# Staged query and key parts: one transfer per product of parts, and expert offsets read inside the expert loop

### What does this kernel compute?

```python
# layer 0, narrow attention
scores = einsum('bhqd,bhkd->bhqk', q, k) / sqrt(16)     # causal
vals, idx = top_k(scores, 32)                           # softmax over these alone
# layer 1, second narrow attention: plain causal softmax of q k^T / sqrt(16)
# layer 1, experts
rw, sel = top_k(softmax(xf @ router_w), 2)
h = gelu(einsum('nc,ecf->enf', xf, w1e))
y = (einsum('enf,efc->nec', h, w2e)[sel] * rw).sum()
```

### What was edited?

`staged` issues twelve transfers where it issued six: each of the six products gets its own transfer of 16 destination rows for each side, with a plain source. The semaphore counts grow from 96 to 192. In `moe`, TensorE reads three expert offsets ahead of the route stage, and the other twenty one by one at the top of the loop's turns, three tiles ahead of their use.

```diff
-RUNS = (((0, 3, 0, True), (48, 2, 1, True), (80, 1, 2, True)),
-        ((0, 3, 0, False), (48, 2, 0, False), (80, 1, 0, False)))
...
-                        pe.wait_ge(s["st%d" % (dh % 2)], (b * 4 + dh // 2 + 1) * 96)
+                        pe.wait_ge(s["st%d" % (dh % 2)], (b * 4 + dh // 2 + 1) * 192)
...
-                        pe.wait_ge(s["st%d" % g], (b + 1) * 96)
+                        pe.wait_ge(s["st%d" % g], (b + 1) * 192)
...
-                first = [pe.value_load(expert_u[0:1, j:j + 1], min_val=0, max_val=(E - 1) * SM.WCOLS)
-                         for j in range(SM.TILES)]
+                first = {}
+                def expert_of(j):
+                    first[j] = pe.value_load(expert_u[0:1, j:j + 1], min_val=0, max_val=(E - 1) * SM.WCOLS)
+                for j in range(3):
+                    expert_of(j)
...
                 for j in range(SM.TILES):
+                    if j + 3 < SM.TILES:
+                        expert_of(j + 3)
...
                 for side in range(2):
-                    for row, n, first, repeats in RUNS[side]:
-                        if repeats:
-                            src = dram[side, first, g, :, h0:h1, :].unsqueeze(0)\
-                                .to_broadcast([n, 16, h1 - h0, N])
-                        else:
-                            src = dram[side, first:first + n, g, :, h0:h1, :]
-                        sp.dma_start(dst[row:row + 16 * n, side, :, :], src).then_inc(done, 16)
+                    for t, term in enumerate(TERMS):
+                        sp.dma_start(dst[16 * t:16 * t + 16, side, :, :], dram[side, term[side], g, :, h0:h1, :])\
+                          .then_inc(done, 16)
```

### What does the profiler show before the change?

How to read it: one execution, slowest core, us unless ns; L and a number is a source line. 1 busy time by engine, 2 the same in 40 slices (tenths; PEclk the granted TensorE clock), 3 DMA queues, 4 the chain that set the end, 5 groups by cost and what they waited for, 6 DMA issues and landing times. The chain is left out here.

```text
span 6107.6 us, 83052 instructions
## 1 busy us (share of the span) xinstructions
PE 4512.7 (74%) x30341; PEld 2897.9 (47%) x30341; DVE 4110.7 (67%) x8455; ACT 2746.5 (45%) x6035; POOL 1905.5 (31%) x1563
## 2 busy tenths in 40 slices
PE   4444478888676858888677658988777577998676
PEld 2333345656333544666433444666533454666334
DVE  5999957777885656777786656877787655223530
ACT  2334315665343623666344541666445350553333
POOL 2555512343323421343322430343333440000001
PEclk7665689999787979999888879999878788999788
DMA  3000000000102020000202120000021111000212
GB/s 120 11 11 25 1 21 27 15 15 11 51 17 88 30 83 24 12 13 9 55 22 68 41 80 33 12 13 12 15 61 34 63 41 38 12 10 13 56 60 72
DMA packets 106730, 213.54 MB, mean 35 GB/s; under 512 B 19128, under 2 KB 64032, under 8 KB 102952
## 3 DMA queue, kind: packets, MB, share of 16 engines
q1 hardware_dynamic: 98136, 190.91, 9.9%
q0 software_dynamic: 6144, 16.79, 0.9%
q10 hardware_dynamic: 2048, 0.53, 0.0%
HBM read 154.38 MB, written 49.73 MB: 33 GB/s over the span
## 5 line engine op out<-in xcount | busy, mean ns | idle before, releaser
L1497 DVE MAX8 vals<-work 128x8 f32<-128x128 f32 (+7 forms) x1536 | 1080.6, 743 | 0.4
L1866 POOL TENSOR_SCALAR keep<-ssb,vals 128x128 bf16<-128x128 f32 (+7 forms) x512 | 876.5, 1724 | 0.0
L470 PE MATMUL ring<-ident,pr 128*128 128x128 f32 x2304 | 487.7, 333 | 488.3 <-POOL pr L1871 439.4
L1511 DVE MATCH_REPLACE8 work<-vals,work 128x128 f32<-128x128 f32 (+7 forms) x1024 | 750.9, 739 | 0.0
L1853 POOL TENSOR_TENSOR pool_step<-ones 128x2 f32<-128x2 f32 x256 | 50.0, 195 | 2242.8 <-DVE vals L1497 2242.1
L577 PE MATMUL pA<-SC 128*128 128x512 f32 (+3 forms) x1536 | 625.0, 517 | 140.9 <-ACT SC L1206 116.0
L1871 POOL TENSOR_TENSOR pr<-keep,pr 128x128 f32<-128x128 bf16 (+7 forms) x512 | 648.2, 1289 | 0.0
L470 PEld LDWEIGHTS ring<-ident,pr 128*128 128x128 f32 x2304 | 334.6, 170 | 642.6 <-POOL pr L1871 466.7
L1145 ACT ACTIVATE prT<-ring 128x512 f32<-128x512 f32 (+1 forms) x768 | 380.4, 496 | 541.1 <-PE ring L470 533.0
L1626 DVE TENSOR_REDUCE nmax<-pA 128x1 f32<-128x1024 f32 (+7 forms) x512 | 382.5, 750 | 258.5 <-PE pA L578 247.4
L1497 DVE MAX8 vals<-ssb 128x8 f32<-128x128 f32 (+7 forms) x512 | 362.9, 750 | 282.9 <-ACT ssb L1133 266.5
(11 more groups left out here) (224 smaller groups left out, 8270.5 us busy)
## 6 DMA issues: line engine op xcount, KB each, us to landing
SC<-in_w SPq DMA_DIRECT2D x64, 512.0 KB, 8.2
parts<-SC SPq DMA_DIRECT2D x72, 256.0 KB, 2.4
SC<-in_wqkv SPq DMA_DIRECT2D x32, 384.0 KB, 2.9
stage<-parts SPq DMA_DIRECT2D x64, 192.0 KB
rows_out<-SC SPq DMA_DIRECT2D x92, 128.0 KB, 1.7
SC<-rows_in SPq DMA_DIRECT2D x20, 512.0 KB, 3.9
SC<-parts SPq DMA_DIRECT2D x24, 384.0 KB
stage<-parts SPq DMA_DIRECT2D x64, 128.0 KB
```

What stands on the lines that cost most here:

```text
L470: mm = pe.transpose(r[:, blk % 4 * P:blk % 4 * P + P], pr0[:, p % 2, blk * P:blk * P + P], ident[:, :])
L1497: m = v.max(vals0[:, y, i, 8 * n:8 * n + 8], src[:, lo:hi])
L1511: done[i] = cht.mark(v.match_replace(out=work0[:, lo:hi], in_to_replace=vals0[:, y, i, 8 * n:8 * n + 8], in_values=src[:, lo:hi], imm_valu ...
L1866: pool.tensor_scalar(keep0[:, lo:hi], ssb0[:, p % 2, lo:hi], vals0[:, p % 2, i, TOPK - 1:TOPK], None, ALU.is_ge).then_inc(s["k"], 1)
```

### How fast was the old version?

| | before |
|---|---|
| time, median of 3 runs | 6109.72 us (6103.54 to 6121.14) |
| the profiled execution's own time | 6109.4 us |
| its span in the trace | 6107.6 us |
| mean granted TensorE clock | 0.855 |
| PE busy | 4512.7 us (74%) |
| DVE busy | 4110.7 us (67%) |
| ACT busy | 2746.5 us (45%) |
| POOL busy | 1905.5 us (31%) |
| DMA | 213.54 MB, mean 35 GB/s |

### Faster or slower?

The kernel needs nearly the same time, 0.37% less.

| | before | after |
|---|---|---|
| time, median of 10 runs | 6109.19 us (6099.55 to 6121.75) | 6089.07 us (6076.89 to 6099.36) |
| ratio, 95% interval | | 0.9963 (0.9951 to 0.9976) |
| the profiled execution's own time | 6109.4 us | 6095.92 us |
| its span | 6107.6 us | 6094.1 us |
| mean granted TensorE clock | 0.855 | 0.853 |

The change makes the kernel 0.37% faster, about 20 us by the medians; 44 us were forecast.

A forecast was written before the change was run, and what follows sets the result against it. The prediction took the path to run through SyncE's queue and TensorE's own register reads. Its terms summed as 26 + 8 + 3 + 27 - 20 = 44 us gained, so 6066 us, range 6035 to 6096 us.

The forecast's parts named there:

- 26 us for the rows of maxima in the last sequence: Last sequence: with staging spread, maxima land near 5717 instead of 5743, saving 26 of the 30.2 us TensorE waits.
- The reading of the DMA view: Staging, last sequence: peaks are one product's 16-row transfers over all engines; the plateau is two or three products' on two or three.
- The estimate of 20 us for the staging: Last sequence: 24 transfers of 16 rows each should be done about 20 us after the first issue.
- 8 us for the first staging: First top-k attention: waits 20.3 us for staging; half as much lies before it and goes faster, gaining 8 us.
- 3 us for the maxima in the other three sequences: Other three sequences: waits for maxima total 17 us beside a busy VectorE; 3 us taken as gain.
- 27 us for the shorter stall of register reads: Ahead of the route stage, three sequences: three reads instead of 23 gain 9 us each, 27 us, though scatters hold top-k work.
- 20 us for the reads in the loop: Loop of `moe`: twenty reads cost up to 16 us per sequence, partly hidden behind queued matmuls; 5 each, 20 us lost.
- The strongest way to the other side: Staging and loop: 16-row transfers don't spread, reads fully exposed, 64 us against 27 gained: about 6150 us; slower had chance 0.04.

### Why the forecast of 44 us held in sign and range and came out at half the size

The main cause of the 20 us: the staging of the second narrow attention no longer keeps the rows of maxima waiting in the last sequence. With the transfers alone changed the kernel was 41 us faster (ratio 0.9932, interval 0.9913 to 0.9951); with the reads alone changed it was 7 us slower (1.0012, 1.0001 to 1.0022). The measured change is the first less what the reads cost. The two parts don't add up to the microsecond: 41 less 7 is 34 us, and the whole change gave 20 us, and 24 us when it was run again; the scatter of the granted clock, below, is as large as the 10 to 14 us that are missing.

- **26 us for the rows of maxima in the last sequence: right.** TensorE's longest wait for them fell from 30.2 to 4.9 us, and the stretch of the last sequence from the load of the output weights to the second group's rows of maxima lasts 118 us in the profile of every kernel that has the new transfers there, 145 us before, and 141 us with the reads alone changed, so up to 4 us of the difference are scatter. The reading of the DMA view was right too: before, three engines of sixteen worked between the peaks (share 0.19, 60 GB/s) and two in the mean while TensorE waited (0.13, 49 GB/s); after, all sixteen did (0.97) at 129 GB/s. The Trainium skill, "DMA: Bandwidth & Descriptors", section "Rules for kernel authors", says the same: the outermost dimension of the access pattern bounds how many engines a transfer uses, a leading broadcast of c copies to c at most. The trace agrees with it for leading dimensions of two and three, by these shares of 0.13 and 0.19; half of the transfers there had a plain source, and outside the short peaks they ran no wider than the broadcast ones. The estimate of 20 us for the staging was short of the 24 us measured; it didn't matter, since the maxima were ready only then (VectorE ended the last at 5725.57 us, SyncE issued their rows at 5725.59).
- **8 us for the first staging: right for the wait, a little large for the time.** The wait fell from 20.3 to 11.9 us. Profiles with and without this part lie 5 us apart; the medians of the two kernels 11 us, within their scatter.
- **3 us for the maxima in the other three sequences: right for the waits.** They fell from 17.0 to 13.1 us.
- **27 us for the shorter stall of register reads: this step failed.** The forecast counted 9 us a sequence, and had itself named the scatters as what holds the top-k work; it should have followed that to the end. The stall did fall, from 56.0 to 16.0 us, but TensorE's wait for `pr`, the masked scores that GpSimd writes for the top-k work, rose from 439.4 to 483.6 us, and took all of it; with the reads alone changed it rose to 480.9 us in the same way. In the first sequence TensorE starts again 14 us sooner after its last routing matmul, runs out of work in 6 us and waits 17.69 us for `pr`; GpSimd issues its sixteen scatters one after the other, 1.27 us each, ahead of the next mask and the next `pr`. From the write of the expert table to the first tile of the loop pass 55.6 us before and 55.7 us after. With the new transfers, three reads ahead and none in the loop the kernel was no faster than with all 23 ahead (ratios to the kernel before 0.9939 against 0.9932).
- **20 us for the reads in the loop: in the right direction, too large, and not outweighed.** The forecast had the two parts of the reads together gain 7 us; they lost. The reads alone made the kernel 7 us slower, and the change as a whole is 16 us slower than its transfers alone (0.9959 against 0.9932, intervals that just overlap). In the profiles the stretch from the first row load to the output lasts 240 to 248 us, 245 in the mean of nine such stretches with reads in the loop, and 237 to 245 us, 242 in the mean of twelve without, the kernel before among them: 3 us a sequence, inside the scatter. The forecast spread the cost evenly; the run with each read in the loop made four times showed that it falls only on the sequences that have top-k work between the tiles, 0.5 us a read, and the last one pays 0.8 us for sixty. With one read a turn TensorE's wait ahead of the loop's first transposes is 4 us longer in all (6.7 to 7.0 us in three profiles against 2.4 to 2.5 us in four). That is the part that the traces place; where the rest of the 7 to 16 us comes from stays open.
- **Left out of the sum: the scatter of the clock.** The wide stages of the second and third sequences lasted 606.4 and 607.0 us in the profile before and 613.3 us in that after, 13 us together, with equal matmul counts. Before and after, second sequence:

```profile
2358.37:2964.77 606.40, 531.07 (x4125) 373.06 (x4126) 455.64 (x891) 365.62 (x848) 224.28 (x177) 0.97 0.06 17
```

```profile
2353.94:2967.21 613.27, 538.88 (x4125) 377.24 (x4126) 454.26 (x891) 365.99 (x848) 223.98 (x177) 0.95 0.07 17
```

TensorE was busy 8 us longer for the same 4125 matmuls, at a granted clock of 0.95 instead of 0.97. A second profile of the unchanged kernel after had 606.4 and 610.0 us in the two sequences, so 613 us doesn't come with the program every time. Still, it came only with the shorter stall: 613.3 us twice with the reads alone changed and twice with three reads ahead and none in the loop, but 606 to 610 us in all three kernels that read the 23 offsets ahead. Whether the shorter stall makes the lower clock likelier is a rival that these runs leave open. The whole executions scatter in the same way: of the ten of the kernel after, five at a granted clock of 0.850 to 0.853 took 6090 to 6099 us, and five at 0.855 or 0.856 took 6077 to 6088 us.

The strongest way to the other side, that transfers of 16 rows don't spread, was wrong by the DMA share of 0.97; the reads in the loop weren't fully exposed.

### What carries over to other kernels?

Look at the busy share of the DMA engines while a transfer is awaited: two of sixteen busy meant here that the shape of the access pattern confined it, and more, smaller transfers with 16 rows outermost can be faster and cheaper to issue. Before counting a removed stall as time, follow the next thing its engine will ask for to whoever makes it; if that one is busy with something else until the old time, nothing is gained. In this kernel four register reads a turn were exposed where other work that waits on semaphores lay in between (0.5 us a read), and free behind queued matmuls (0.8 us for sixty).

### What did the hardware show that was not expected?

- Spread over sixteen engines the staging moved at 129 to 130 GB/s with engines busy all the time (0.97 and 1.05), about 8 GB/s each; confined, 49 GB/s at a share of 0.13, about 24 GB/s each. The spread was worth a factor of 2.6, not of 8. Why an engine moves less when all work on sixteen rows of SBUF was not tried.
- Issuing twelve confined transfers held SyncE for 28.2 us, with single issues of up to 6.9 us (8.9 us elsewhere in the run); twenty-four spread ones took 12.27 us, 0.5 us each.
- With sixty more register reads a sequence TensorE's matmuls took 41 us longer over three sequences, at a granted clock of 0.79 to 0.80 instead of 0.81 to 0.84: of 94 us lost, nearly half were slower matmuls and not waiting.
- Executions of one and the same kernel before, on one chip, ran from 6095.09 us at a mean granted clock of 0.857 to 6136.44 us at 0.850: 0.007 of the clock went with 41 us, twice the change measured here.
